# A hybrid SSM layer on eight cores: stages sorted by placed times, a ring of six, and B products of six states by ScalarE on transposed v

### Which function is being tuned?

```python
x = x + attn_a(layernorm(x))            # diagonal SSM with 128 states, scan over time
x = x + ffn(layernorm(x))               # ternary weight, 1024 x 1024
# attn_b(layernorm(x)), D_INNER = 2048, D_STATE = 16:
xz = x @ W_in
x_branch, z_branch = split(xz)
x_conv = silu(conv4(x_branch) + conv_b)
dt_low, Bm, Cm = split(x_conv @ W_x)
dt = sigmoid(dt_low @ W_dt + b_dt) * 0.099 + 0.001
def step(h, inp):                       # over time, for each of 2048 channels and 16 states
    dA = exp(dt_t[:, :, None] * A[None])
    h = dA * h + (dt_t * x_t)[:, :, None] * B_t[:, None, :]
    y_t = sum(h * C_t[:, None, :], axis=-1)
y = (ys + x_conv * D_param) * silu(z_branch)
x = x + y @ W_out
x = x + ffn(layernorm(x))
```

### Which lines change?

The table of half-step slots gives way to a list of (time, stage) that is sorted, with the times of every stage, in steps, in dictionaries. The ring has six slots instead of five and `KIND` deals the sixteen states anew: 7 G, 3 R and 6 A (the new kind, for P) where there were 6 G, 4 R and 6 P. The B product of six states is no longer v times a diagonal: ScalarE scales rows of transposed v by B (`ab`, two buffers) and TensorE transposes the result back (`pb`). The small sums of the norms move from VectorE to GpSimd and ScalarE, and Ln and Exp on ScalarE become a power on GpSimd.

```diff
-NW, NBB, NCB = 5, 3, 4
-KIND = "GRPGPRPGPRPGPGRG"
-BPE = [n for n in range(NST) if KIND[n] in "PQ"]
+NW, NBB, NCB, NVB = 6, 3, 4, 2
+KIND = "GRAGARGGAGAGARGA"
+BACT = [n for n in range(NST) if KIND[n] == "A"]
...
+PAIR = {'dd': 13.0, 'wz': 4.0, 'dm': 5.95, 'dms': 1.45, 'dh': 0.55, 'v': 1.25, 'vt': 4.0, 've': 4.2, 'zm': 7.0, 'zms': 1.95, 'zt': 0.5, 'g': 1.0,
+        'dx': 2.33, 'yg': 1.6, 'ygs': 0.1, 'yt': 2.6, 'ye': 3.35}
+STEP = {'bB': 4.2, 'gb': 2.44, 'ab': 2.0, 'pb': 0.56, 'bC': 1.18, 'e': 0.945, 'c': 0.77, 'cc': 0.71, 'z': 1.415, 'zs': 2.715}
...
+def step_stages(tl, i, c, p, n, nch, o):
+    kind = KIND[n]
+    if kind in "GR":
+        put(tl, i - o["bB"], ("bB", c, p, n))
+        put(tl, i - o["gb"], ("gb", c, p, n))
+    else:
+        g = max(i - o["ab"], i - n - PAIR["dm"] + PAIR["dms"] + PAIR["ve"] + 0.01)
+        put(tl, g, ("ab", c, p, n, 0), ("ab", c, p, n, 1))
+        put(tl, max(i - o["pb"], g + 0.02), ("pb", c, p, n, 0), ("pb", c, p, n, 1))
+    put(tl, i - o["bC"], ("bC", c, p, n))
+    for jj in range(2):
+        put(tl, i - o["e"] + 0.32 * jj, ("e", c, p, n, jj))
+        put(tl, i + 0.5 * jj, ("s", c, p, n, jj))
+        if kind == "R":
+            put(tl, i + o["c"] + 0.5 * jj, ("c", c, p, n, jj))
+    if c + 1 < nch:
+        put(tl, i + o["cc"], ("cc", c, p, n))
+    if kind != "R":
+        put(tl, i + o["z"], ("z", c, p, n))
+    put(tl, i + o["zs"], ("zs", c, p, n))
...
+    return [st for _, _, st in sorted(tl)]
...
# TensorE, pb
-                            last = pe.matmul(SLOT(s, jj)[:, 128 * tb:128 * (tb + 1)], s_vt[:, TC * jj + 128 * tb:TC * jj + 128 * (tb + 1)],
-                                             tile(s_db, BPE.index(n))[:, 128 * tb:128 * (tb + 1)], start=True, stop=True)
+                            last = pe.matmul(SLOT(s, jj)[:, 128 * tb:128 * (tb + 1)], VB(anum(c, p, n))[:, 256 * tb + 128 * jj:256 * tb + 128 * (jj + 1)],
+                                             s_ident[:, :], is_transpose=True, start=True, stop=True)
...
# ScalarE
-                        act.activation(stat(w, 5), stat(w, 4), AF.Ln, bias=s_konst[:, 0:1]).then_inc(sem[k], 1)
...
+                    elif k == "ab":
+                        _, c, p, n, q = st
+                        i = anum(c, p, n)
+                        act.wait_ge(*after("be", c))
+                        for jj in range(2):
+                            act.wait_ge(*after("ve", c, p, jj))
+                        if i >= NVB:
+                            act.wait_ge(*after("pb", *astep(i - NVB), 1))
                         for tb in (2 * q, 2 * q + 1):
-                            last = act.activation(s_db[:, TC * i + 128 * tb:TC * i + 128 * (tb + 1)], s_ident[:, :], AF.Copy,
-                                                  scale=s_bt[:, 32 * tb + BPE[i]:32 * tb + BPE[i] + 1])
+                            last = act.activation(VB(i)[:, 256 * tb:256 * (tb + 1)], s_vt[:, 256 * tb:256 * (tb + 1)], AF.Copy,
+                                                  scale=s_bts[c % 2][:, NST * tb + n:NST * tb + n + 1])
                         last.then_inc(sem[k], 1)
...
# GpSimd, the norm statistics that VectorE did (l1, l3, l4) and ScalarE's Ln and Exp
+                        pool.tensor_add(stat(w, 3), stat(w, 0), stat(w, 1)).then_inc(sem[k], 1)
+                        pool.tensor_scalar_mul(stat(w, 1), stat(w, 3), -1.0 / DM).then_inc(sem[k], 1)
+                        pool.tensor_sub(stat(w, 5), stat(w, 2), stat(w, 4)).then_inc(sem[k], 1)
+                        pool.tensor_scalar_add(stat(w, 5), stat(w, 5), LN_EPS).then_inc(sem[k], 1)
+                        pool.tensor_tensor(stat(w, 6), stat(w, 5), s_power[:, :], ALU.pow).then_inc(sem[k], 1)
+                        pool.tensor_mul(stat(w, 7), stat(w, 1), stat(w, 6)).then_inc(sem[k], 1)
```

More of the change, by code:

```diff
@@ L25 @@
 LN_EPS = 1e-5
-NW, NBB, NCB = 5, 3, 4
-KIND = "GRPGPRPGPRPGPGRG"
-BPE = [n for n in range(NST) if KIND[n] in "PQ"]
+NW, NBB, NCB, NVB = 6, 3, 4, 2
+KIND = "GRAGARGGAGAGARGA"
+BACT = [n for n in range(NST) if KIND[n] == "A"]
 BPOOL = [n for n in range(NST) if KIND[n] in "GR"]
[L33 to L46, removed]
+CDVE = [n for n in range(NST) if KIND[n] == "R"]
+NORM = {'small': 0.05, 'app': 0.725, 'tp': 0.9, 'te': 1.0}
@@ new lines @@
+FFN = {'fr': 1.025}
+BEGIN = {'t': -112.0, 'heavy': -58.0, 'xi': 3.0, 'sqa': 3.0, 'lag': 1.5, 'xp': 1.0, 'xs': 0.5, 'hab': 1.0, 'ya': 1.0, 'yas': 2.5, 'ra': 0.5,
+         'sqb': 0.0, 'fm': 0.0, 'ff': 1.0, 'pk': 1.5, 'sqc': 0.0, 'j': 2.0, 'wx': 2.5, 'xb': 0.5, 'cv': 1.0, 'ct': 1.5, 'xc': 2.0, 'xd': 1.0,
+         'xds': 0.25, 'dl': 0.5}
+FRONT = {'t': 36.0, 't0': 33.0, 'heavy': 80.875, 'heavy0': 74.0, 'xi': 2.5, 'sqa': 1.625, 'lag': 2.0, 'xp': 0.1, 'xs': 0.5, 'hab': 2.5, 'ya': 0.5,
+         'yas': 1.0, 'ra': 1.0, 'sqb': 0.5, 'fm': 0.0, 'ff': 1.25, 'pk': 2.5, 'sqc': 0.0, 'j': 2.0, 'wx': 2.5, 'xb': 0.5, 'cv': 1.0, 'ct': 1.5,
+         'xc': 2.125, 'xd': 1.0, 'xds': 0.25, 'dl': 1.0}
@@ L48, in ln_table, with put, norm_stages @@
+def put(tl, key, *stages):
+    tl.extend((key, len(tl) + i, st) for i, st in enumerate(stages))
+def norm_stages(tl, c, w, t, step, lag):
     for b in range(NB):
         if w == "A":
-            put(tl, sq0 + step * b - 1, ("sm", c, w, b))
-        put(tl, sq0 + step * b, ("sq", c, w, b))
+            put(tl, t + step * b - 0.5, ("sm", c, w, b))
+        put(tl, t + step * b, ("sq", c, w, b))
+    t += step * (NB - 1) + NORM["small"]
     if w != "A":
-        put(tl, t - 1, ("l1", c, w))
+        put(tl, t, ("l1", c, w), ("l0", c, w))
@@ L54, in ln_table @@
     put(tl, t, ("l2", c, w))
[L55 to L58, removed]
+    put(tl, t + 0.1, ("l3", c, w), ("l5", c, w), ("rs", c, w), ("l4", c, w))
+    t += lag
     for b in range(NB):
[L60 to L66, removed]
+        put(tl, t + NORM["app"] * b, ("app", c, w, b))
+        put(tl, t + NORM["tp"] + NORM["app"] * b, ("tp", c, w, b))
+        put(tl, t + NORM["te"] + NORM["app"] * b, ("te", c, w, b))
@@ L95, in ffn_spread, with post_stages @@
-def ffn_spread(tl, c, w, t):
+            g = t + step * (2 * b + h)
+            put(tl, g, ("fm", c, w, b, h))
+            put(tl, g + FFN["fr"], ("fr", c, w, b, h))
+def post_stages(tl, c, t, o):
+    for h in range(2):
+        for b in range(NB):
+            g = t + o["half"] * h + o["oa"] * b
+            put(tl, g, ("oa", c, h, b))
+            put(tl, g + o["ob"], ("ob", c, h, b))
+            put(tl, g + o["or"], ("or", c, h, b))
+        for e in range(2):
+            put(tl, t + o["half"] * h + o["lw"] + e, ("lw", c, 2 + 2 * h + e))
+    e = norm_stages(tl, c, "D", t + o["half"] + o["sq"], o["oa"], o["lag"])
+    e += o["fm"]
+    ffn_stages(tl, c, "D", e, o["ff"])
+    for b in range(NB):
+        put(tl, e + o["ff"] * (2 * b + 1) + o["yo"], ("yo", c, b))
+    return e
@@ L97, in ffn_spread, with front_stages @@
+def front_stages(tl, c, t, o):
+    for b in range(NB):
+        put(tl, t + o["xi"] * b, ("xi", c, b))
+    if c:
+        for i in range(3):
+            put(tl, t + 0.5 * i, ("dq", c, i))
+    e = norm_stages(tl, c, "A", t + o["sqa"], o["xi"], o["lag"])
+    put(tl, e + o["xp"], ("xp", c))
+    put(tl, e + o["xp"] + o["xs"], ("xs", c))
+    put(tl, e + o["xp"] + o["xs"] + o["hab"], ("hab", c))
+    t = e + o["xp"] + o["xs"] + o["hab"] + o["ya"]
     for b in range(NB):
         for h in range(2):
-            g = t + 5 * (2 * b + h) // 2
@@ L100, in ffn_spread @@
-            put(tl, g, ("fm", c, w, b, h))
-            put(tl, g + 2, ("fr", c, w, b, h))
-def post_table(tl, c, t):
-    for h in range(2):
+            g = t + o["yas"] * (2 * b + h)
+            put(tl, g, ("ya", c, b, h))
+            put(tl, g + o["ra"], ("ra", c, b, h))
+    e = norm_stages(tl, c, "B", t + o["ra"] + o["yas"] + o["sqb"], 2 * o["yas"], o["lag"])
+    e += o["fm"]
+    ffn_stages(tl, c, "B", e, o["ff"])
+    for b in range(NB):
+        put(tl, e + o["ff"] * (2 * b + 1) + o["pk"], ("pk", c, b))
@@ new lines, in front_stages, with heavy_stages @@
+    return norm_stages(tl, c, "C", e + o["ff"] + FFN["fr"] + o["sqc"], 2 * o["ff"], o["lag"])
+def heavy_stages(tl, c, t, o):
+    for j in range(NJ):
+        s = t + o["j"] * j
+        put(tl, s - o["wx"], ("wx", c, j), ("dg", c, j))
+        put(tl, s, ("ix", c, j), ("hl", c, j))
+        put(tl, s + o["xb"], ("xb", c, j))
+        put(tl, s + o["cv"], ("ho", c, j), ("cv", c, j))
+        put(tl, s + o["ct"], ("ct", c, j))
+        put(tl, s + o["ct"] + 0.01, ("ci", c, j))
+        put(tl, s + o["xc"], ("xc", c, j))
+    t += o["j"] * (NJ - 1) + o["xc"] + o["xd"]
+    for j in range(NJ):
+        put(tl, t + o["xds"] * j, ("xd", c, j))
+    t += o["xds"] * (NJ - 1)
+    put(tl, t + o["dl"], ("dl", c))
+    put(tl, t + o["dl"] + 0.1, ("bo", c))
+    put(tl, t + o["dl"] + 0.5, ("bt", c))
+    put(tl, t + o["dl"] + 1.0, ("be", c))
+    return t + o["dl"] + 1.0
@@ new lines, in weights_stages, with pair_stages @@
+def weights_stages(tl, t):
```

(182 more changed lines are left out.)

107 lines of the change are left out of this document (40 added, 67 removed).

### Where does the old version spend its time?

How to read it: one execution, slowest core, us unless ns; L and a number is a source line. 1 busy time by engine, 2 the same in 40 slices (tenths; PEclk the granted TensorE clock), 3 DMA queues, 4 the chain that set the end, 5 groups by cost and what they waited for, 6 DMA issues and landing times.

```text
span 4590.7 us, 90201 instructions; the slowest of 8 cores (4563.9 to 4590.7 us)
## 1 busy us (share of the span) xinstructions
PE 3484.2 (76%) x24354; PEld 2742.8 (60%) x24354; DVE 3416.4 (74%) x3766; ACT 2658.1 (58%) x4837; POOL 3352.3 (73%) x1681
## 2 busy tenths in 40 slices
PE   3166778777878778877888787887788778887776
PEld 2046656666666656656666665666666566566674
DVE  5038877778777877778777787778877787778883
ACT  3156666466655666556665656656665566655552
POOL 0238777777787777777778777877778777787993
PEclk8598999889999889998999899998899989988888
DMA  8835455544544455454654545445454545545452
GB/s 225 272 98 158 126 171 148 146 151 133 175 146 146 150 150 160 147 174 120 176 156 142 163 134 168 153 148 154 142 170 137 172 128 164 165 142 176 141 159 89
DMA packets 371284, 708.47 MB, mean 154 GB/s; under 512 B 41648, under 2 KB 79792, under 8 KB 363824
## 3 DMA queue, kind: packets, MB, share of 16 engines
q1 hardware_dynamic: 370800, 702.70, 51.1%
HBM read 649.85 MB, written 52.69 MB: 153 GB/s over the span
## 4 chain that ended last, share of the span: by engine, by line
PE 43%; issue 16%; DVE 13%; ACT 13%; POOL 7%; DMA 6%; DVEq 1%; ACTq 0%; SPq 0%; POOLq 0%
PE ps_y L863 11%; PE ps_s L838 9%; DVE s_ring L1235 5%; POOL s_ring L1093 3%; DVE s_ring L1245 3%; POOL s_ring L1085 3%; PE ps_a L773 2%; ACT s_xln L923 2%; PE ps_b L773 2%; PE ps_b L764 2%; PE ps_a L798 2%; PE ps_a L812 2%; PE ps_a L764 2%; PE ps_a L782 2%; PE ps_b L782 2%
## 5 line engine op out<-in xcount | busy, mean ns | idle before, releaser
L1093 POOL TENSOR_TENSOR s_ring<-s_ring 128x1024 f32<-128x1024 f32 x768 | 1809.2, 2363 | 883.6 <-ACT s_Hcar L1030 836.5
L1085 POOL TENSOR_TENSOR s_ring<-s_v,s_ring 128x1024 f32<-128x1024 f32 x640 | 1510.1, 2364 | 36.1 <-DVE s_v L1222 31.2
L1023 ACT ACTIVATE ps_s<-s_dt,s_Aneg 128x512 f32<-128x512 f32 x1280 | 864.8, 687 | 959.7 <-DVE s_ring L1245 944.8
L863 PE MATMUL ps_y<-s_ident,s_ring 128*128 128x128 f32 x8192 | 1176.1, 292 | 260.9 <-POOL s_ring L1093 258.3
L863 PEld LDWEIGHTS ps_y<-s_ident,s_ring 128*128 128x128 f32 x8192 | 1018.6, 152 | 357.9 <-issue 330.9
L1235 DVE TENSOR_TENSOR_SCAN s_ring<-ps_s,s_Hcar,s_ring 128x512 f32<-128x512 f32 x672 | 841.3, 1272 | 108.3 <-POOL s_ring L1085 107.7
L1235 DVE TENSOR_TENSOR_SCAN s_ring<-s_ring,s_Hcar,ps_s 128x512 f32<-128x512 f32 x672 | 842.9, 1266 | 65.5 <-PE ps_s L838 51.1
L838 PE MATMUL ps_s<-s_db,s_vt 128*128 128x128 f32 x6144 | 849.3, 290 | 48.6 <-DVE s_ring L1235 48.2
L838 PEld LDWEIGHTS ps_s<-s_db,s_vt 128*128 128x128 f32 x6144 | 807.1, 205 | 99.5 <-issue 75.8
L1235 DVE TENSOR_TENSOR_SCAN ps_s<-ps_s,s_Hcar,s_ring 128x512 f32<-128x512 f32 x448 | 557.4, 1276 | 37.0 <-POOL s_ring L1085 33.9
L1023 ACT ACTIVATE s_ring<-s_dt,s_Aneg 128x512 f32<-128x512 f32 x768 | 518.4, 714 | 4.0 <-PE ps_y L863 3.5
(11 more groups left out here) (182 smaller groups left out, 4539.1 us busy)
## 6 DMA issues: line engine op xcount, KB each, us to landing
s_ring<-bcr SPq DMA_DIRECT2D x1664, 256.0 KB, 4.0
s_w<-wlin_t SPq DMA_DIRECT2D x48, 1024.0 KB, 6.7
s_winx<-win_t SPq DMA_DIRECT2D x128, 256.0 KB, 4.1
s_winz<-win_t SPq DMA_DIRECT2D x128, 256.0 KB, 4.2
s_x<-x SPq DMA_DIRECT2D x32, 512.0 KB, 5.6
s_ring<-Win SPq DMA_DIRECT2D x8, 2048.0 KB, 17.3
park<-s_x SPq DMA_DIRECT2D x32, 512.0 KB, 3.4
s_dg<-cdiag SPq DMA_DIRECT2D x128, 128.0 KB, 2.8
```

The costliest lines, as they stand in the source:

```text
L863: last = pe.matmul(yblock(tb, jj), WT(s, jj)[:, 128 * tb:128 * (tb + 1)], s_ident[:, :], is_transpose=True, start=False, stop=(n == NST - ...
L1023: act.activation(to, tile(s_dt[p % 2], jj), AF.Exp, scale=s_Aneg[:, a:a + 1]).then_inc(sem[k], 1)
L1085: pool.tensor_tensor(W(s), pair(s_v[p % 2], 0), both(BB(bnum(c, p, n))), ALU.mult).then_inc(sem[k], 1)
L1093: pool.tensor_tensor(W(s), W(s), both(CB(s)), ALU.mult).then_inc(sem[k], 1)
```

### How fast was the old version?

| what | value |
|---|---|
| median of 3 runs | 4597.05 us (4591.87 to 4693.15) |
| profiled execution, span of its slowest core | 4590.7 us |
| spans of the 8 cores | 4563.9 to 4590.7 us |
| busy: TensorE, VectorE, GpSimd, ScalarE | 3484.2, 3416.4, 3352.3, 2658.1 us |
| chain of waits: PE, issue, DVE, ACT, POOL, DMA | 43%, 16%, 13%, 13%, 7%, 6% |
| granted TensorE clock, mean | 0.901 of full |

### Did it help?

Run time went down by 7.8%.

| | before | after |
|---|---|---|
| median | 4628.75 us (4 runs) | 4248.56 us (4 runs, 4242.03 to 4343.2) |
| ratio after to before, 95% interval | | 0.922 [0.918, 0.927], faster |
| profiled execution, slowest core | 4590.7 us | 4248.9 us |
| first scan of the state steps begins at | 311.5 us | 309.7 us |

What follows compares the result with a forecast made beforehand. Waits from order and buffers were taken to bound the kernel as much as work: GpSimd's 3194 + 151 = 3345 us at 86% busy take 3890 us, plus 500 us of start and end gives 4390 us, range 4190 to 4680.

Steps and rivals of the forecast that it cites:

- Order and buffers bound it as much as work does.: State steps, 360 to 4450 us: no engine saturated, about a fifth of the stretch lost in waits between in-order queues.
- GpSimd gets 151 us more.: GpSimd in the state steps: 22 to 23 products in 16 steps, 64 more of 2.36 us, +151 us.
- VectorE loses 85 us of C products: VectorE in the state steps: 128 fewer C products of 0.666 us, -85 us, and some small statistics without a number.
- TensorE gains nothing ... diagonal products and transposes are equally dear.: TensorE, six B states: same number of 128x128 f32 products, diagonal products 138 ns and transposes 144 ns, so no gain.
- ScalarE gets 690 us more and ends near 3220 us.: ScalarE: 1536 new activations at 0.45 us, +690 us, less diagonals (64 us) and most loads for Ln (37 us).
- The rival: State steps: fuller ScalarE delays exponentials and carry copies, share stays 78%, about 4780 us; slower by over 2% had 0.18.
- GpSimd's busy share of the steps rises from 78% to 86%: State steps: fewer waits raise GpSimd's busy share to about 86%, so its 3345 us of work take 3890 us.
- start and end stay at 500 us: Outside the state steps: the 500 us of start and end are hardly shortened by the change.

### Why was the prediction right, and where a step of it was wrong?

The time forecast was 4390 us (4190 to 4680), the measured one 4248.6 us, so the range held and the side was right; but the gain was 7.8% where about 4.5% was forecast. The price of TensorE's products was read wrongly, VectorE's statistics had no number, and GpSimd's busy share, on which the sum rests, was a guess that came out too low: that the forecast came within 3.3% is partly luck.

**Main cause.** GpSimd's idle time fell from 1238 to 676 us of the span while its work rose from 3352 to 3573 us. About half of the gain came with the work: the whole change but for the stage order of before, with the A scaling placed three steps ahead of its state, took 4426 us (ratio 0.961, interval 0.951 to 0.971). With the A scaling two steps ahead the same kernel took 4705 us, so the gain of the work hangs on its place too. The other half, from 4426 to 4249 us, came with the placed and sorted order, and only with the sixth ring slot: with five slots and all of the new work the new order took 4490 us and the old one 4424 to 4466 us. So that order without the slot is about 1% slower than the old one, and the slot in the old order does nothing. In the new order with five slots GpSimd's wait moved from the C products (22 us left) to the B products (549 us), where it waits for TensorE to free a slot; with six it is 58 us there and 230 us at the C products. Two things stay open. TensorE's granted clock was lower in the slower kernels (0.872 in the new order with five slots, 0.884 in the old order with six, 0.899 in the changed kernel), and what of these differences is clock was not separated. And the new order with six slots on the old work was not run.

**"Order and buffers bound it as much as work does."** Right, by the same numbers. The kernel before with nothing but the new order, so with five slots and the old work, took 1.1% longer; GpSimd waited 780 us ahead of its B products, 740 us of it for the transposes of TensorE that free a slot.

**GpSimd gets 151 us more.** Its products rose by 151 us (1809.2 + 1510.1 to 1959.1 + 1510.9). Left out of the forecast were the statistics it took over, 70 us in all, the power on 4 columns at 1.04 us each among them.

**VectorE loses 85 us of C products "and some small statistics".** The C products lost 81 us. The statistics were 117 us in the kernel before, more than the C products, and the forecast named them without a number. With them put back on VectorE and ScalarE the changed kernel took 4393 us, 3.4% more. The timeline of the kernel before shows why they are dear: a 128x4 operation with two inputs in SBUF took 2.21 us because it ended only with the GpSimd product of 2.36 us that ran beside it; another took 0.15 us when none did. The Trainium skill, SBUF — State Buffer, section Who interferes with whom, says that a VectorE instruction with two SBUF inputs contends with a GpSimd instruction that reads SBUF, because its second input comes through the read interface that the two engines share, and that this contention is an exclusive lock; the trace agrees, end for end within 0.01 us. VectorE's scans of the steps, with one data input in PSUM and one in SBUF, kept their lengths beside GpSimd: those of the kernel before that take a carry lasted 1248 to 1293 ns, all 1792 of them. On ScalarE the same stages cost table loads: 57 of them, 73 us, at L911, L996 and L1036 of the kernel before. What of the 3.4% is due to either engine was not tried apart. The Trainium skill, ScalarE: Activation LUTs, section What ACT_TABLE_LOAD costs, gives about 1283 ns for the load; the rows have 1283.

**"TensorE gains nothing ... diagonal products and transposes are equally dear."** This step was wrong: it put the relief of TensorE at nothing. It divided the busy time of the row by its count, 849.3/6144 = 138 ns, and took the count for products. The code makes 384 steps x 2 tiles x 4 blocks = 3072 products, so each full f32 product has two records and takes 276 ns, where the f32 transpose has one of 151 ns (463.2/3072). TensorE was relieved of 386 us there. With the same product as a full product with the identity, nothing else changed, TensorE's row rose by 372 us and the kernel took 4366 us, 117 us or 2.8% more: that part of the gain the step had put at nothing.

**ScalarE gets 690 us more and ends near 3220 us.** The new activations took 654.7 us. The total was 3049.9, in part because scale and bias by number instead of by tile also shortened old activations (see the last part). The rival, that a fuller ScalarE would hold GpSimd's busy share at 78% and the time at 4780 us, did not come true: ScalarE's idle time ahead of the exponentials fell from 960 to 141 us.

**GpSimd's busy share of the steps rises from 78% to 86%; start and end stay at 500 us.** The share was the guess that carried the sum, and it was mis-sized: 3391.6 us of work in a stretch of 3748 us are 90%, where 3345 us of work in 3890 us were forecast. Start and end stayed at 501 us, with the first scan at 309.7 us against 311.5.

**Parts reinforce each other.** Undone alone from the changed kernel, the sixth slot costs 241 us, the statistics 144, the cheap product 117, the deal of states 102, and the order 177 (each by the lowest time of its kernel against 4249 us). That is 781 us for a gain of about 348 (4597.05 to 4248.56): they are not terms of a sum. The prices of single steps hold only next to the rest.

### What carries over to other kernels?

In a pipeline of in-order engines, look after a re-ordering for the wait on the same engine's other stage: here an order that lets a producer run ahead gained nothing until the buffer was as deep (4490 us with five slots, 4249 with six), and the deeper buffer nothing until the order used it (4424 to 4466 us with five, 4426 to 4437 with six). Before pricing a matmul by its row, count the products in the code and divide by that, not by the records. Tiny operations on an otherwise full engine deserve a row of their own: here 117 us of VectorE lay in operations on four columns, and putting them back, with their table loads on ScalarE, cost 3.4%.
